# Running score maxima read from PSUM by VectorE instead of from ScalarE's copies in SBUF

**Trace summary.** One profiled execution on the slowest core, in us unless ns is written; L12 is line 12 of the kernel. 1 busy time (PEld: TensorE's weight loads), 2 busy tenths in 40 slices (PEclk: granted clock), 3 DMA queues, 4 the chain that ended last, 5 costly groups with the idle time before them and its releaser, 6 DMA issues.

```text
span 679.0 us, 12419 instructions; the slowest of 8 cores (674.8 to 679.0 us)
## 1 busy us (share of the span) xinstructions
PE 607.8 (90%) x4718; PEld 447.0 (66%) x4718; DVE 454.6 (67%) x828; ACT 303.1 (45%) x667; POOL 316.5 (47%) x351
## 2 busy tenths in 40 slices
PE   6768988998999899969996999899999996976996
PEld 6745855765776586738673867585647574765684
DVE  2888668779457845974597459645984386264785
ACT  1436695545324532533253325432532055341775
POOL 1553614586146534643464345332622355462672
PEclk9979998999999999989998999899999997997799
DMA  8820000030311012001200130014131100000000
GB/s 234 261 63 1 26 8 17 20 91 1 77 47 47 17 34 64 15 15 33 64 15 16 32 85 16 16 47 125 63 121 36 32 1 1 4 29 0 1 1 32
DMA packets 20379, 30.75 MB, mean 45 GB/s; under 512 B 4704, under 2 KB 7264, under 8 KB 20320
## 3 DMA queue, kind: packets, MB, share of 16 engines
q1 hardware_dynamic: 20320, 29.96, 15.1%
HBM read 29.43 MB, written 0.52 MB: 44 GB/s over the span
## 4 chain that ended last, share of the span: by engine, by line
PE 59%; DVE 25%; ACT 7%; issue 4%; DMA 2%; POOL 1%; SPq 1%; DVEq 0%; POOLq 0%; ACTq 0%
DVE prob_lo L1193 7%; DVE score L1187 7%; PE ps_s L65 7%; PE ps_s L66 6%; PE ps_s L67 6%; PE ps_x L65 5%; PE ps_u L65 5%; PE ps_u L67 5%; PE ps_u L66 5%; PE ps_x L66 4%; PE ps_x L67 4%; DVE qp_lo L1161 3%; PE ps_s L715 2%; DMA x_in<-in_x 2%; DVE top L1173 2%
## 5 line engine op out<-in xcount | busy, mean ns | idle before, releaser
L65 PE MATMUL ps_s<-qp_hi,hT_hi 128*128 128x320 f16 (+15 forms) x512 | 138.9, 288 | 13.6 <-ACT score L884 13.2
L66 PE MATMUL ps_s<-qp_lo,hT_hi 128*128 128x320 f16 (+15 forms) x512 | 137.8, 286 | 0.0
L67 PE MATMUL ps_s<-qp_hi,hT_lo 128*128 128x320 f16 (+15 forms) x512 | 137.5, 286 | 0.0
L1553 POOL TENSOR_TENSOR acc<-acc,score 128x480 f32<-128x480 f32 (+14 forms) x120 | 107.7, 898 | 62.1 <-ACT score L901 51.3
L1173 DVE TENSOR_TENSOR top<-top,score 128x480 f32<-128x480 f32 (+14 forms) x120 | 67.5, 563 | 100.2 <-ACT score L884 99.3
L65 PE MATMUL ps_u<-prob_hi,rows 128*128 128x320 f16 (+15 forms) x512 | 132.5, 279 | 0.0
L66 PE MATMUL ps_u<-prob_lo,rows 128*128 128x320 f16 (+15 forms) x512 | 132.0, 279 | 0.0
L67 PE MATMUL ps_u<-prob_hi,rows 128*128 128x320 f16 (+15 forms) x512 | 131.6, 279 | 0.0
L884 ACT ACTIVATE score<-ps_s,q_back 128x512 f32<-128x512 f32 (+15 forms) x128 | 61.6, 487 | 127.4 <-PE ps_s L607 126.1
L1187 DVE TENSOR_TENSOR score<-score,top_row 128x512 f32<-128x512 f32 (+15 forms) x128 | 88.4, 700 | 24.4 <-ACT top_row L891 24.4
L900 ACT ACTIVATE prob_hi<-score 128x512 f16<-128x512 f32 (+15 forms) x128 | 54.7, 427 | 63.3 <-DVE score L1187 62.9
(11 more groups left out here) (208 smaller groups left out, 1262.9 us busy)
## 6 DMA issues: line engine op xcount, KB each, us to landing
w_raw<-in_w_all SPq DMA_DIRECT2D x64, 256.0 KB, 2.6
wm<-in_w_mod SPq DMA_DIRECT2D x4, 512.0 KB, 7.3
x_in<-in_x SPq DMA_DIRECT2D x2, 1024.0 KB, 9.3
xr<-in_x SPq DMA_DIRECT2D x2, 1024.0 KB, 11.0
wm_a<-in_w_mod SPq DMA_DIRECT2D x2, 1024.0 KB, 6.9
wm_b<-in_w_mod SPq DMA_DIRECT2D x2, 1024.0 KB, 8.0
gu_words<-in_gu_packed SPq DMA_DIRECT2D x1, 704.0 KB, 6.3
x_mine<-in_x_own SPq DMA_DIRECT2D x1, 512.0 KB, 10.3
```

The lines of the kernel that those rows point to most:

```text
L65: nc.tensor.matmul(dst, stat[0], mov[0], start=start, stop=False)
L66: nc.tensor.matmul(dst, stat[0], mov[1], start=False, stop=False)
L67: return nc.tensor.matmul(dst, stat[1], mov[0], start=False, stop=stop)
L1553: tt(acc[:, :, STEP * k:], acc[:, :, STEP * k:], tile_view(score, k), ALU.add).then_inc(acc_step, 1)
```

**Old kernel.**

- time, median of 3 runs: 687.74 us (680.11, 687.86)
- profiled execution, own time: not recorded apart from its span
- profiled execution, span of the slowest core: 679.0 us (674.8 to 679.0 over the cores)
- TensorE matmuls busy: 607.8 us, 90% of the span
- VectorE busy: 454.6 us, 67%
- ScalarE busy: 303.1 us, 45%
- GpSimd busy: 316.5 us, 47%
- mean granted TensorE clock, slowest core: 0.963 of full speed
- chain of waits, by engine: PE 59%, DVE 25%, ACT 7%, issue 4%, DMA 2%

**Task.**

```python
h = _layernorm(x) * (1 + ca) + sa
k = einsum('ihd,bpd->biph', W_K, h); q = einsum('ihd,bpd->biph', W_Q, h); v = einsum('ihd,bpd->biph', W_V, h)
scores = einsum('biph,biqh->biqp', k, q)
masked = scores * mask - 1e10 * (1.0 - mask)          # mask: lower triangle
attn = softmax(masked / sqrt(d_head), axis=-1)
z = einsum('biqp,biph->biqh', attn, v)
x = x + ga * einsum('df,bqf->bqd', W_O, z_flat)
h = _layernorm(x) * (1 + cb) + sb
x = x + gb * ffn(h)                                    # silu(gate) * up, down, RMS norm
```

**Modification.** VectorE reads the score tile in its PSUM bank, unscaled, instead of ScalarE's scaled copy. Its wait for that copy stays. TensorE may write into a bank once the maximum of the tile before in it has been taken (`top_step`), where it waited for the copy (`s_copied`). The scale `q_back` is applied where the overall maxima are laid on a diagonal: a multiplication of two operands becomes one of three.

```diff
@@ scores(g, k), TensorE
             if n >= 2:
-                pe.wait_ge(s_copied, n - 1)
+                pe.wait_ge(top_step, n - 1)
@@ turn_weights(w), TensorE
             if w == 0:
 
-                pe.wait_ge(s_copied, KT * G)
+                pe.wait_ge(top_step, KT * G)
@@ maxima(g, k), VectorE
             if k == 0:
                 if g:
                     dve.wait_ge(spread_ready, g)
-                nc.vector.tensor_copy(top[:, :, :], tile_view(score, 0)).then_inc(top_step, 1)
+                nc.vector.tensor_copy(top[:, :, :], s_bank(n, 0)).then_inc(top_step, 1)
             else:
                 dve.wait_ge(top_step, n)
-                tt(top[:, :, STEP * k:], top[:, :, STEP * k:], tile_view(score, k), ALU.max).then_inc(top_step, 1)
+                tt(top[:, :, STEP * k:], top[:, :, STEP * k:], s_bank(n, k), ALU.max).then_inc(top_step, 1)
@@ overall_maxima(g), VectorE
-            tt(top[:, :, :].rearrange("p h n -> p (h n)").rearrange("p (b n) -> p b n", n=P),
-               ident[:, :].unsqueeze(1).to_broadcast([P, n, P]), most[:, :].unsqueeze(2).to_broadcast([P, n, P]),
-               ALU.mult).then_inc(diag_ready, 1)
+            stt(out=top[:, :, :].rearrange("p h n -> p (h n)").rearrange("p (b n) -> p b n", n=P),
+                in0=ident[:, :].unsqueeze(1).to_broadcast([P, n, P]), scalar=q_back[:, g % 2:g % 2 + 1],
+                in1=most[:, :].unsqueeze(2).to_broadcast([P, n, P]), op0=ALU.mult, op1=ALU.mult).then_inc(diag_ready, 1)
```

**Estimate beforehand.** The prediction took TensorE to set the pace in the score stages. Slips of 4.5 us (backlog turns), 2.8 us (other later starts) and 2 us (first two stages) made 9 us, 6 after absorption: 694 us, between 685 and 703.

**Outcome.** New time over old: 1.029, so slower.

The change made the kernel slower: 706.55 us (706.01 to 707.29), where the kernel before took 687.58 us (680.11 to 687.86). The ratio is 1.029, 95% interval 1.023 to 1.035.

A forecast was written before the change was run, and what follows sets the result against it.

The forecast's parts named there:

- The place: Score stages: added latency is hidden inside a stage and shows at its start, where score tile 2 waits for the maximum.
- a turn in which VectorE is not behind: Four later stage starts: the bank is late by the maximum alone, 0.7 us each, 2.8 us in all.
- tile 2 takes 2.46 us as before: Start of the shown stage: tile 2 starts near 367.6 us, keeps its 2.46 us, and the next product slips 1.5 us.
- The backlog turns: Three stage starts with VectorE still on other work: the product after tile 2 slips 1.5 us each, 4.5 us in all.
- The first two stages: Score stages with normalisation and exponentials between the maxima: may add 2 us.
- What is absorbed: Waits that follow the slips: a third of the 9 us sum should vanish there, leaving 6 us.
- about 0.2 us more: First tile's 512-column maximum, read from PSUM instead of SBUF: about 0.2 us longer, from 0.41 us in SBUF.
- no real difference for the others: Maxima of the tiles after the first, read from PSUM: no real difference in their time.

**Why the prediction was wrong.**

The prediction was 694 us, between 685 and 703, most likely within 2%; the kernel took 706.55 us, 2.9% more than before.

**Main cause.** A score bank comes free only after VectorE's maximum, and at the start of each score stage that maximum comes late. Score tile 2 then starts after a longer idle time of TensorE, and mostly at half its clock. With the later release alone, and every maximum still read from SBUF, the kernel took 706.3 us; with tiles 0 and 1 of each stage put back as they were, and the other fourteen changed, it took 688.8 us. With matmuls of no use run during the wait (the filling), so that the clock stays up while the bank comes free no sooner, it took 698.5 us, against 706.1 us for the whole change beside it and 687.6 us for the kernel before.

**The place was right.** The prediction put the loss at the start of the stages and nothing inside them. That is what the run with the first two tiles put back shows.

**The wait was sized nearly right, but for the last turn.** The prediction gave 0.7 us to a turn in which VectorE is not behind. In turn 3 tile 2 started 0.02 us after the first maximum began before, and 0.75 us after (229.24 and 229.22 before, 230.96 and 230.21 after). With the filling the clock was 1.00 from the first maximum of turn 2 to that of turn 7, and these five turns took 329.3 us. The kernel before took 328.5 us, of which its own two half-clock stretches cost 3.4 us, so about 325.1 us at full clock. The wait alone is by this estimate the difference, about 4.2 us, where the prediction's terms for these turns (three of 0.7 us and two of 1.5 us) make 5.1.

**The step that failed: "tile 2 takes 2.46 us as before".** It took its duration from a row at full clock and put it behind a longer wait; the clock got no term in the sum. Before the change TensorE had been idle 1.92 us ahead of tile 2 in turn 3, the granted clock was 1.00, and the matmuls were 0.35 us long. After 2.66 us of idle time the stretch had a granted clock of 0.51, they were 0.58 us long, and the tile took 3.93 us instead of 2.28: 1.65 us more, over twice the wait that was counted. On this core it happened in every one of turns 1 to 7. From the first maximum of turn 2 to that of turn 7 the kernel took 328.5 us before (clock 0.99), 338.7 us with the change (0.96) and 329.3 us with the change and the filling (1.00). So the half clock costs the changed kernel 9.4 us there. As the kernel before lost 3.4 us to it in the same turns, it makes about 6 us of the 10.2 us of loss, and the wait the other 4. The Trainium skill, "TensorE: Matmul & The Clock Gate", section "HAM oscillation — how this bites in real kernels", describes a loop whose waits put the clock back to half, so that each next group starts slow and pays again; the trace agrees, with tile 2 of turn 3 in a stretch at 0.51 and the other turns of this core alike.

The idle time just ahead of the tile doesn't decide it alone. On core 7 of the second run of the whole change tile 2 of turn 1 ran at full clock after 3.39 us of idle time (2.28 us to its mask). On core 2 of the kernel before that of turn 6 took 3.96 us to its mask after 2.12 us:
```profile
101.48 0.36 PE L65 MATMUL ps_s<-qp_hi,hT_hi 128*128 128x448 f16 x1 [3.39 <-DVE top L1170]
...
103.76 0.18 PE L607 MATMUL ps_s<-mask,ident 128*128 128x32 bf16 x1
```
```profile
430.68 0.40 PE L65 MATMUL ps_s<-qp_hi,hT_hi 128*128 128x448 f16 x1 [2.12 <-ACT score L884]
...
434.64 0.18 PE L607 MATMUL ps_s<-mask,ident 128*128 128x32 bf16 x1
```
In turns 1 to 7 the kernel before had a tile 2 of over 3 us to its mask in 12 of 56 cases on its eight cores. The changed kernel had it in 40 of 42, on the six cores of its two profiles that had no 0.81 stretch in those turns. The change made an occasional event into nearly a rule.

**The backlog turns.** The prediction gave 1.5 us to each of the three turns in which VectorE is late with decoding. Two lost 2.6 and 1.5 us (first maximum to the mask of tile 3: 6.06 to 8.69 us and 6.21 to 7.69 us), though in both the kernel before already had a half-clock stretch there. With the filling both took 5.96 us; on a core of before whose half clock lay ahead of the maximum that part took 4.57 us, so the wait is 1.4 us, as predicted. The last was sized wrong. There no product that needs VectorE stood behind tile 2, and before the change tile 2 began at 491.66, 3 us ahead of the maximum at 494.64; now it can't begin until the maximum is taken. From the first maximum to the mask of tile 3 it took 1.4 us before, 5.2 us with the filling and 6.5 us with the change: 3.7 us for the wait, where 1.5 was predicted, and 1.3 us for the clock. From that maximum to the mask of the last tile it took 37.2 us before and 42.3 us after.

**The first two stages.** The prediction added 2 us, with turn 1 also in its term for the turns without backlog. The first maximum of turn 2 stood at 166.1 us before and at 165.2 us after on core 5: nothing was lost there. On the slowest cores, which set the time, it was another matter, as told below.

**What is absorbed.** It said a third. Up to the last score tile core 5 had lost 14.3 us (531.83 to 546.17), about 8 of it wait and 7 clock, less 0.9 won ahead of turn 2. Cores that were granted no 0.81 stretch took about 675 us before and 688 us with the change, so next to nothing came back.

**What stays open.** The slowest core is mostly one with a 0.81 stretch in turns 0 to 3. Those cores took about 685 us before, 701 to 702 us with the change and 696 us with the filling: 16 to 17 us of loss where the others lose 13. No trace of the kernel before has such a core, but the run with the first two tiles put back, whose stage starts are those of the kernel before, has four (core 2: 0.81 over 161 us). From the first maximum of turn 3 to the last score tile they took 301 to 303 us, and such cores of the changed kernel 314 to 317 us: the same 13 us as elsewhere. The additional 3 us lie ahead of that, in turn 1: the first maximum of turn 1 stands at 103.8 us on core 2 of that run and at 103.4 us on core 0 of the changed kernel, that of turn 2 at 169.1 and 171.6 us. From its first maximum to the mask of tile 3 core 2 of that run took 4.8 us and core 0 of the changed kernel 7.9 us, VectorE's maximum first and then the mask:
```profile
103.80 1.35 DVE L1170 TENSOR_SCALAR top<-score,q_scale 128x512 f32<-128x512 f32 x1
...
108.59 0.19 PE L607 MATMUL ps_s<-mask,ident 128*128 128x32 bf16 x1
```
```profile
103.43 0.68 DVE L1170 COPY top<-ps_s 128x512 f32<-128x512 f32 x1
...
111.34 0.19 PE L607 MATMUL ps_s<-mask,ident 128*128 128x32 bf16 x1
```
On core 5, without such a stretch, this part of turn 1 got 3.5 us longer (3.8 to 7.2 us), but the first maximum of turn 2 came no later for it. It is likely that TensorE sets the pace of the slowed turns (158.5 of the 161 us of that stretch are matmuls), so that nothing absorbs the loss there; no run tests this. Why the clock falls to 0.81 at all is open too.

**What to carry to other kernels.**

If a wait ahead of TensorE gets longer, do not carry the duration of the work behind it over: read the granted clock at that place, and count the tile at half clock as a case of its own. Freeing a bank by the slower of two readers cost nothing that could be measured inside the stages here, and all of it where that reader comes in late from the stage before; look at the first tiles of each stage. Where such a wait can't be removed, look for useful products to put into it; here only matmuls of no use were tried, and they gave back 7.6 of 18.5 us. Compare several cores before taking a duration as the usual one: of the kernel before, core 5 was among the best.

**What the runs showed of the hardware that was not expected.**

Reading the maximum's operand from PSUM made the tiles after the first shorter and not equal. The rows are instructions of the running maximum, ns minimum/median/maximum, core 5, before and then after:
```profile
L1173 DVE TENSOR_TENSOR top<-top,score x120: 182/493/1531, 55.6 to 532.5; 128x480 f32<-128x480 f32 x8, 128x448 f32<-128x448 f32 x8, 128x416 f32<-128x416 f32 x8, 128x384 f32<-128x384 f32 x8
...
L1170 DVE COPY top<-score x8: 414/428/1355, 50.8 to 494.6; 128x512 f32<-128x512 f32 x8
```
```profile
L1173 DVE TENSOR_TENSOR top<-top,ps_s x120: 177/422/655, 54.8 to 546.9; 128x480 f32<-128x480 f32 x8, 128x448 f32<-128x448 f32 x8, 128x416 f32<-128x416 f32 x8, 128x384 f32<-128x384 f32 x8
...
L1170 DVE COPY top<-ps_s x8: 677/684/692, 50.0 to 503.9; 128x512 f32<-128x512 f32 x8
```
The slowest maximum fell from 1531 to 655 ns, and the spread of the copy vanished, while its median rose from 428 to 684 ns. The prediction had the copy right (about 0.2 us more, 0.26 measured) and expected no real difference for the others; their median fell from 493 to 422 ns. The Trainium skill, "VectorE: DVE Perf Modes", section "Why PSUM operands drop a tier", says that a PSUM operand keeps an operation on 32-bit floats in VectorE's slowest mode, 1×; the copy's 684 ns against 428 agrees. Why the long cases of the two-operand maximum vanished was not tested. VectorE's busy time on the slowest core fell from 454.6 to 440.8 us, and none of it reached the time.

Matmuls of no use can be too many: from the first maximum of turn 7 to the mask of tile 3 it took 6.5 us without them, 8.3 us with 32 and 5.2 us with 15. With 32 the kernel's executions spread from 702.5 to 714.4 us; what made that spread was not looked into.
